# Batch 0's maxima row placed in two parts, and batch 1's high keys moved by ScalarE, in an attention and experts kernel

**Profiler page.** How to read it: one execution, slowest core, us unless ns; L and a number is a source line. 1 busy time by engine, 2 the same in 40 slices (tenths; PEclk the granted TensorE clock), 3 DMA queues, 4 the chain that set the end, 5 groups by cost and what they waited for, 6 DMA issues and landing times.

```text
span 415.6 us, 8149 instructions
## 1 busy us (share of the span) xinstructions
PE 385.5 (93%) x2725; PEld 246.6 (59%) x2725; DVE 270.7 (65%) x602; ACT 191.9 (46%) x405; POOL 175.5 (42%) x190
## 2 busy tenths in 40 slices
PE   7979798899999999899989999999999999999874
PEld 7758455566667666566545465756555555555542
DVE  7884786977776767643544685952466666655547
ACT  3424556556565655454513342314455555555110
POOL 4332133056562525343000764145277777774400
PEclk9999999999999998998969999969999999999999
DMA  8865725236252513108301934722033333332188
GB/s 279 255 141 119 150 74 135 69 98 159 56 152 54 153 53 81 53 5 229 96 0 23 350 166 100 136 60 77 27 101 98 103 99 102 101 103 65 65 315 303
DMA packets 34381, 49.91 MB, mean 120 GB/s; under 512 B 5190, under 2 KB 29030, under 8 KB 33830
## 3 DMA queue, kind: packets, MB, share of 16 engines
q1 hardware_dynamic: 27444, 36.27, 31.6%
q0 software_dynamic: 3744, 10.23, 8.0%
q10 hardware_dynamic: 3154, 2.90, 2.1%
HBM read 27.19 MB, written 9.34 MB: 88 GB/s over the span
## 4 chain that ended last, share of the span: by engine, by line
PE 77%; DVE 12%; issue 4%; DMA 3%; SPq 1%; POOL 1%; ACT 0%; DVEq 0%; POOLq 0%; ACTq 0%
PE bank L877 12%; PE bank L800 9%; PE bank L895 7%; PE bank L502 7%; PE bank L600 6%; PE bank L562 6%; DVE mx L1236 5%; PE bank L815 4%; PE bank L628 4%; PE bank L527 3%; PE bank L863 3%; PE bank L586 2%; DMA wgu<-chosen 2%; PE bank L887 2%; PE bank L550 2%
## 5 line engine op out<-in xcount | busy, mean ns | idle before, releaser
L989 ACT ACTIVATE probs<-bank 128x512 f32<-128x512 f32 x128 | 72.7, 597 | 61.4 <-PE bank L586 61.2
L1236 DVE TENSOR_REDUCE mx<-bank 128x2 f32<-128x512 f32 x112 | 74.1, 684 | 32.3 <-PE bank L562 32.1
L562 PE MATMUL bank<-kst,qst 48*128 48x256 f32 x224 | 48.4, 323 | 9.4 <-DVE mx L1236 8.8
L1736 POOL DMA_INDIRECT chosen<-ob,dest x39 | 40.4, 1035 | 29.9 <-DVE ob L1571 20.5
L586 PE MATMUL bank<-qst,kst 50*128 50x256 f32 x256 | 51.9, 325 | 0.8 <-DMA qst<-mrow 0.8
L562 PEld LDWEIGHTS bank<-kst,qst 48*128 48x128 f32 x224 | 31.7, 187 | 32.3 <-DVE mx L1236 18.3
L879 PE MATMUL bank<-second_wgu,hbT 128*64 128x352 f32 x156 | 50.6, 466 | 0.0
L877 PE MATMUL bank<-wgu,hbT 128*64 x156 | 50.6, 466 | 0.0
L1725 POOL DMA_INDIRECT gathered<-h_rows,tok x39 | 38.3, 983 | 22.8 <-issue 11.3
L895 PE MATMUL bank<-wd,hgT 96*64 x156 | 37.0, 379 | 0.6 <-DVE hgT L1565 0.6
L600 PE MATMUL bank<-probs,vst 128*32 128x256 f32 x512 | 36.4, 404 | 1.2 <-ACT probs L989 1.2
(11 more groups left out here) (207 smaller groups left out, 761.5 us busy)
## 6 DMA issues: line engine op xcount, KB each, us to landing
wgu<-in_wgu SPq DMA_DIRECT2D x2, 2464.0 KB
qst<-qk_hi SPq DMA_DIRECT2D x28, 128.0 KB, 3.1
kst<-qk_hi SPq DMA_DIRECT2D x28, 128.0 KB, 3.5
mod<-mod_scr SPq DMA_DIRECT2D x8, 384.0 KB, 3.6
wd<-in_wd SPq DMA_DIRECT2D x2, 1232.0 KB
h_rows<-h SPq DMA_DIRECT2D x16, 128.0 KB, 3.1
wgu<-chosen SPq DMA_DIRECT2D x4, 512.0 KB, 7.1
wgu<-chosen SPq DMA_DIRECT2D x2, 1024.0 KB, 7.7
```

Source lines behind the costliest of these rows:

```text
L562: mm = pe.matmul(SM[e][:, qt * SEQ:(qt + 1) * SEQ], qst[b % STACKS][rows, pair, qt * P:qt * P + P], kst[b % STACKS][rows, pair, :], start= ...
L989: act.activation(probs[:, (g % 2) * 4 + j], ST[h % 2][:], ACT.Exp).then_inc(exp_done, 1)
L1236: dve.tensor_reduce(mx[b % 2][:, :, at], SM[e][:].rearrange("p (t k) -> p t k", t=TPB), AX.X, ALU.max).then_inc(max_done, 1)
L1736: pool.indirect_dma_start(chosen, bass.IndirectOffsetOnAxis(ap=dest[:, n:n + 1], axis=0), ob[n % 4][:], None).then_inc(ob_out[n % 4], 16)
```

**Old kernel.**

| what | value |
|---|---|
| median of 3 runs | 416.69 us (416.51 to 419.74) |
| the profiled execution's own time | 417.6 us |
| its span | 415.6 us |
| TensorE (PE) busy | 385.5 us (93%) |
| VectorE (DVE) busy | 270.7 us (65%) |
| ScalarE (ACT) busy | 191.9 us (46%) |
| PE busy from 28.1 to 34.2 us | 4.00 of 6.10 us |
| PE busy from 34.2 to 43.0 us | 7.92 of 8.80 us |
| PE busy from 43.0 to 64.8 us | 18.55 of 21.80 us |

**Computes.**

```python
h = _layernorm(x) * (1 + ca) + sa
x = x + ga * attention(h, Wq, bq, Wk, bk, Wv, bv, Wo, bo)   # 8 batches, 256 tokens, 16 heads of 16
h = _layernorm(x) * (1 + cb) + sb
x = x + gb * ffn(h)         # 14 routed experts, top 2, and a shared one

# inside attention:
scores = einsum('bhqd,bhkd->bhqk', q, k) / sqrt(16)
attn = softmax(scores, axis=-1)
out = einsum('bhqk,bhkd->bhqd', attn, v) @ Wo + bo
```

**Patch.** The maxima of batch 0 are computed in the order of heads 0 to 7, then 8 to 15. The first eight are turned into bank `PV`, kept in `mrow_first` (a part of `att`) and put into the query stack for pairs 0 to 3; the other eight follow through `C` and `mrow` for pairs 4 to 7. ScalarE issues the DMA of each high part and SyncE that of each low part. Scores of heads 0 to 7 wait for the first part alone. `project_k(1)` comes before the last turn of maxima, `project_v(0)` behind the first two scores, and the projections of batches 1 and 2 one pair of heads later. ScalarE itself issues the four moves of batch 1's high keys, ahead of keeping the second part of the maxima. The first two pairs of heads have no maxima of batch 1 beside them; the next four have four each.

```diff
-FIRST_MAXIMA = (1, 4, 2, 4, 2, 4, 2, 2, 2, 4)
+FIRST_MAXIMA = (0, 0, 4, 4, 4, 4, 2, 2, 3, 4)
+        mrow_first = att[0:PAIRS].bitcast(F32R)
         def first_head(i):
-            return i // PAIRS, (0, 2, 4, 6, 1, 3, 5, 7)[i % PAIRS]
+            return i // 4 % 2, (0, 2, 1, 3)[i % 4] + i // PAIRS * 4
...
+            def place_first_maxima(part):
+                done, rows, into, pairs = ((first_m_lo, mrow_first, first_mrow_in, slice(0, 4)), (m_lo, mrow, mrow_in, slice(4, PAIRS)))[part]
+                sp.wait_ge(done, 1)
+                sp.dma_start(qst[0][PARTS + 1:ROWS_OF + PARTS + 2:ROWS_OF, pairs].bitcast(F32), rows[0:PAIRS, 1, :].bitcast(F32)).then_inc(into, 16)
...
             move_queries(0)
             move_keys(0)
+            place_first_maxima(0)
             move_q_hi(1)
-            place_maxima(0)
             move_q_lo(1)
-            move_keys(1)
+            place_first_maxima(1)
+            move_k_lo(1)
             move_queries(2)
             move_keys(2)
...
+            def turn_first_maxima(part):
+                pe.wait_ge(max_done, PAIRS * (part + 1))
+                for qt in range(TPB):
+                    mm = pe.transpose((PV, C)[part][0:PAIRS, qt * P:(qt + 1) * P], mx[0][:, qt, PAIRS * part:PAIRS * (part + 1)], ident[:])
+                mm.then_inc((first_psM, psM)[part], 1)
...
-                        pe.wait_ge(mrow_in, 32 * (b + 1))
+                        pe.wait_ge(mrow_in if b > 0 else first_mrow_in, 32 * (b + 1))
+                    if (b, h) == (0, PAIRS):
+                        pe.wait_ge(mrow_in, 32)
...
             project_q(1, tiles=(0,))
+            turn_first_maxima(0)
             first_maxima(10)
             project_q(1, tiles=(1,))
             first_maxima(12)
             first_maxima(14)
-            pe.wait_ge(hT_done, 4)
-            turn_maxima(0)
             project_k(1)
-            pe.wait_ge(wv_in, 16)
-            project_v(0, PV)
+            turn_first_maxima(1)
+            pe.wait_ge(max_done, HEADS)
             def beside_first_slot(h):
                 if h == 0:
+                    pe.wait_ge(wv_in, 16)
+                    pe.wait_ge(first_m_lo, 1)
+                    project_v(0, PV)
                     pe.wait_ge(m_lo, 1)
                     turn_tokens(2, C)
+                if h == 2:
                     pe.wait_ge(v_done, 1)
                     project_v(1, PV)
                     project_q(2)
                     project_k(2)
-                if h == 2:
+                if h == 4:
                     pe.wait_ge(k_lo, 6)
                     project_v(2, B)
-                if h == 4:
+                if h == 5:
                     pe.wait_ge(wmod_rows_in, 16)
                     modulation_rows()
-                if h == 5:
                     pe.wait_ge(v_done, 3)
                     turn_tokens(3, B)
...
+            def keep_first_m_hi(part):
+                act.wait_ge((first_psM, psM)[part], 1)
+                act.activation((mrow_first, mrow)[part][0:PAIRS, 0, :], (PV, C)[part][0:PAIRS, 0:SEQ], ACT.Copy, scale=-1.0
+                               ).then_inc((first_m_hi, m_hi)[part], 1)
+                act.wait_ge((first_m_hi, m_hi)[part], 1)
+                act.dma_start(qst[0][PARTS:ROWS_OF + PARTS + 1:ROWS_OF, 4 * part:4 * part + 4].bitcast(F32),
+                              (mrow_first, mrow)[part][0:PAIRS, 0, :].bitcast(F32)).then_inc((first_mrow_in, mrow_in)[part], 16)
...
             modulate(1, C)
+            keep_first_m_hi(0)
             keep_q_hi(1)
-            keep_m_hi(0)
-            act.wait_ge(m_hi, 1)
-            act.dma_start(qst[0][PARTS:ROWS_OF + PARTS + 1:ROWS_OF].bitcast(F32), mrow[:, 0, :].bitcast(F32)).then_inc(mrow_in, 16)
             keep_k_hi(1)
+            act.wait_ge(k_hi, 4)
+            act.wait_ge(keys_set, 3)
+            for i in (0, 1):
+                move_part(act, kst[1], split_of(1)[0][:, 2:4], i, moved_k[1])
+            keep_first_m_hi(1)
...
                         if h == 1:
                             modulate(2, C)
+                        if h == 3:
                             keep_q_hi(2)
                             keep_k_hi(2)
...
                 if i == 8:
                     keep_k_lo(0)
+                if i == 11:
+                    keep_first_m_lo(0)
                 first_max_unit(i)
-            keep_m_lo(0)
             keep_q_lo(1)
+            keep_first_m_lo(1)
             keep_k_lo(1)
...
-                    if (b, h) == (0, 1):
+                    if (b, h) == (0, 3):
                         keep_v(1, PV)
                         keep_q_lo(2)
+                    if (b, h) == (0, 5):
+                        keep_v(2, B)
...
                     if b == 0:
-                        if h == 1:
+                        if h == 3:
                             keep_k_lo(2)
-                        if h == 3:
-                            keep_v(2, B)
```

More of the change, by code:

```diff
@@ L252, in adaln_block @@
         mrow_in = flag("mrow_in")
+        first_psM, first_m_hi, first_m_lo, first_mrow_in = flag("first_psM"), flag("first_m_hi"), flag("first_m_lo"), flag("first_mrow_in")
         psS, exp_done = flag("psS"), flag("exp_done")
@@ L395, in move_keys @@
                 move_k_lo(b)
+            def place_first_maxima(part):
+                done, rows, into, pairs = ((first_m_lo, mrow_first, first_mrow_in, slice(0, 4)), (m_lo, mrow, mrow_in, slice(4, PAIRS)))[part]
+                sp.wait_ge(done, 1)
+                sp.dma_start(qst[0][PARTS + 1:ROWS_OF + PARTS + 2:ROWS_OF, pairs].bitcast(F32), rows[0:PAIRS, 1, :].bitcast(F32)).then_inc(into, 16)
             def place_maxima(b):
-                for done, part in ((m_hi, 0), (m_lo, 1)) if b > 0 else ((m_lo, 1),):
+                for done, part in ((m_hi, 0), (m_lo, 1)):
                     sp.wait_ge(done, b + 1)
@@ L1258, in first_max_unit @@
                 e, pair = first_head(i)
-                at = PAIRS * e + pair
+                at = pair // 4 * PAIRS + e * 4 + pair % 4
                 dve.wait_ge(psMax, i + 1)
@@ L1262, in first_max_unit, with keep_first_m_lo @@
                                   ).then_inc(max_done, 1)
+            def keep_first_m_lo(part):
+                rows = (mrow_first, mrow)[part]
+                dve.wait_ge((first_m_hi, m_hi)[part], 1)
+                dve.scalar_tensor_tensor(out=rows[0:PAIRS, 1, :], in0=(PV, C)[part][0:PAIRS, 0:SEQ], scalar=-1.0,
+                                         in1=rows[0:PAIRS, 0, :].bitcast(F32), op0=ALU.mult, op1=ALU.subtract
+                                         ).then_inc((first_m_lo, m_lo)[part], 1)
             def keep_m_lo(b):
```

**Predicted.** No engine alone was taken to set the pace around the change; TensorE, ScalarE and VectorE wait on each other. The head start is spent, leaving 416.7 - 0.3 = 416.4 us, range 414.6 to 418.3 us.

**Effect.** The kernel now needs 1.1% more time.

The changed kernel takes 423.01 us against 419.01 us of the kernel before (medians of 22 runs each, run together). The ratio is 1.0114, with a 95% interval from 1.0081 to 1.0148: slower by about 4.8 us. The forecast was 416.4 us beside 416.69 us, so no change. The medians hold some disturbed runs, which the ratio leaves out; the first trace after is of such a run (span 428.6 us), so a second one of the same kernel (span 418.5 us) is used wherever lengths are compared.

What follows compares the result with a forecast made beforehand.

Steps and rivals of the forecast that it cites:

- the head start: On TensorE, batch 1's key projection fills the 2.10 us wait for the last maxima of batch 0.
- the first scores: On TensorE, the first scores run near 31.6 us instead of 34.51, about 3 us earlier.
- ScalarE's delay: ScalarE keeps high keys, issues four moves (2.50 us), keeps the second maxima row; first exponential near 34.9 us, where it was.
- The feared 1.14 us per move: ScalarE's issue of a move might take 1.14 us against SyncE's about 0.62, so four moves take 4.6 us.
- the step from there to the first maxima of batch 1: On TensorE, the turn of tokens and three projections come around heads 2 and 3, ending near 41.6 us instead of 40.97.
- the packed maxima: Batch 1's maxima, four per pair of heads: twelve with one pair less take about 12.9 us instead of 13.75.
- what follows has the old order: Heads 10 and 11 come near 54.5 us instead of 54.72; the head start is spent and the order behind is unchanged.
- strongest way to a slower end: ScalarE's four moves take 4.6 us, exponentials start 2 us later and nothing behind absorbs it: 418.5 us.

**Why the prediction was wrong.**

Times "from the end of the warm-up" are counted from the first matmul behind TensorE's warm-up, because the warm-up itself took 4.64 to 6.16 us in the traces. In the kernel before that matmul starts at 6.93 us.

**The main cause.** ScalarE issues four moves between keeping batch 1's keys and keeping the second part of batch 0's maxima. That holds ScalarE for 2.63 us, just when TensorE and the first exponentials wait for it: TensorE stands idle for 1.87 us and then runs its next projection at the lower clock, in 3.65 us instead of 1.99 us. With these moves back on SyncE and everything else of the change kept, the kernel took 415.55 us (0.9965 of before, interval 0.9942 to 0.9988) instead of 1.0114 of before. With the moves on ScalarE but behind the first exponentials it took 416.14 us (0.9944, interval 0.9902 to 0.9985). With small activations of 3.11 us in the moves' place and the moves on SyncE, the wait (2.06 us) and the slow projections came back in the trace; its four runs were too far apart to give a time. So it is ScalarE's time at that place that costs, whatever fills it, and not the queue.

**Right: the head start and the first scores.** The prediction had the key projection fill the wait for the maxima and the first scores 3 us earlier. They came 3.29 us earlier, counted from the end of the warm-up.

**Nearly right: ScalarE's delay.** It had the moves at 2.50 us and the first exponential at 34.9 us. The four moves took 2.63 us and the exponential came 0.76 us later than that (28.73 instead of 27.97 us from the end of the warm-up). The step that was off is the one ahead of the moves: the prediction had ScalarE keep batch 1's high keys from 30.3 us, but ScalarE waited for all eight matmuls of the key projection, in the kernel before as well, and began 0.81 us later than that. The feared 1.14 us per move did not come; each took 0.62 to 0.66 us.

**Wrong: the step from there to the first maxima of batch 1, called 41.6 us.** On the common count, from the end of the warm-up, that is 34.67 us, and it was 37.33 us. The prediction saw that the delay eats the head start but took the rest at full speed. TensorE stood idle for 1.87 us there, and behind it ran for some 3.5 us at the lower clock: eight matmuls of the value projection took 3.65 us instead of 1.99 us. With transposes put into the wait the clock stayed at 1.00 and the first maxima came at 35.72 us. So of the 2.66 us that were missed, 1.61 us were the low clock and 1.05 us the rest, 0.76 us of it the later first exponential. The clock was in no term of the sum.

**Wrong: the packed maxima, and "what follows has the old order".** From there to heads 10 and 11 the prediction counted 12.9 us, by taking one pair of heads off the old stretch of 13.75 us. It read twelve maxima with four pairs there; by the kernel and its trace they were thirteen, and now they are twelve with three pairs. It took 13.77 us with the moves on SyncE and 13.82 us with ScalarE's moves placed later, and 14.79 us in the changed kernel. With SyncE issuing, TensorE's waits in it add up to 2.53 us (0.78 us for VectorE three times) instead of 2.17 us, with one pair less, and the eight matmuls of a pair's scores and maxima fill 1.27 us each time instead of 0.68 to 1.04 us, because they no longer start two at a time. From heads 10 and 11 to the turn of batch 1's maxima it assumed the old 3.98 us. That took 4.82 us at full clock with the moves placed later. Of the 0.84 us more, 0.60 us are at heads 10 and 11, whose scores and maxima fill 1.27 us instead of 0.67 us, and 0.36 us are a longer wait for VectorE at the next pair (0.87 instead of 0.51 us); 0.1 us is won elsewhere. So the packing was mis-sized by 0.9 and 0.8 us. It is not the main loss: with the packing in, but the moves on SyncE, the kernel is not slower than before. But that version is 2.40 us late where the change ends and regains it far behind it (below), so the packing is not shown to be free.

**The whole.** At the first output projection, counted from the end of the warm-up, the changed kernel is 6.75 us behind the kernel before, and with SyncE issuing 2.40 us. The difference is 4.35 us, and 4.28 us of it are there at the end of batch 2's projections, ahead of the first maxima of batch 1 (37.33 against 33.05 us): 2.03 us are the later turn of tokens, 1.66 us the value projection at the lower clock, and the rest the scores of heads 2 and 3, which wait for the late exponentials. With SyncE issuing, TensorE then waits 0.95 us in front of those maxima; the changed kernel waits about as long a little later, 1.22 us for the low keys of batch 2 instead of 0.19 us. The spans of the two traces differ by 5.1 us (418.5 and 413.4 us), of which 0.93 us is the longer warm-up. The prediction's strongest way to a slower end named the right place, four moves on ScalarE with nothing behind that absorbs them, and gave it 418.5 us; but it hung it on a slow issue, and the loss came at the ordinary issue time.

**What stays open.** The version with SyncE issuing is 2.40 us late at the first output projection and still ends 0.35% faster than before. In the traces it regains 3.4 us from the last output projection to the first expert matmul (62.1 us, from 224.15 to 286.26 us, against 65.5 us in both traces of before), where the change touches nothing. The granted clock from 265 to 300 us is 1.00 in it and 0.90 in both traces of before, which over 35 us is worth 3.5 us. Why the clock falls in one and not in the other was not tried. The changed kernel shows 62.1 us in its second trace and 65.5 us, again at 0.90, in its first. So 0.9965 does not show that placing the row in two parts gains anything. Open as well is another low stretch: in five of the six traces with the packed maxima the granted clock falls to 0.50 for some 6 to 20 us, beginning between 51 and 63 us, and in the kernel before it is 1.00 there; the trace with the stand-in work has none.

**What to carry to other kernels.**

A DMA moved to another engine's queue costs that engine its issue time, here 0.62 to 0.66 us each, in its program order; look at what stands behind it on that engine and who waits for it, and put it where the engine would sit idle (the same four moves a few instructions later cost nothing here). The Trainium skill, on the page "Trainium Kernel Development and Optimization", section "Key Constraints", says that issuing from several engines only saves issue time of the sequencer; here it took 2.5 us off SyncE, for whose moves TensorE had no wait in the kernel before, and spent 2.63 us on ScalarE, for which it waited. Price a new wait of TensorE with what runs behind it at half clock as well, and when work is packed more densely on a helper engine, follow its backlog into the first stretch behind the packing, and look in the trace whether matmuls that used to start together still do.

**What the runs showed of the hardware.**

- An idle wait of TensorE of 1.87 us was followed by two windows of 2 us at 0.54 and 0.60 of the full clock in the changed kernel, one of 2.06 us by some 6 us at 0.50 with the stand-in work; one of 2.10 us in the kernel before was followed by none. The length of one wait alone does not tell.
- Filling the wait with 1.91 us of transposes kept the clock up there, and a stretch of 20 us at 0.50 came some 15 us after them. This busy work did not buy the time back.
- Two matmuls with operands in different rows (48 or 50 rows each, from row 0 and from row 64) started within 0.01 us of each other: a pair's four scores and four maxima filled 0.67 to 1.04 us, and 1.27 us where both came from the same rows.
- A move of 128 KB to the key stack landed 3.1 to 4.1 us after its issue (medians near 37 us in three kernels).
- Four moves issued by ScalarE took 2.63 us on the critical path and 3.54 us where activations ran beside the first; SyncE took 2.50 us for the same four in the kernel before and 3.38 us in the version with its moves restored.
